# W1l ahead of the last piece of x, and the scale, flag and high-part steps two pieces later in a GraphSAGE kernel's head

### What is the reference?

```python
def sage_conv(x, edge_index, Wl, bl, Wr):
    src, dst = (edge_index[0], edge_index[1])
    agg = segment_sum(x[src], dst, num_segments=3125)
    cnt = segment_sum(ones, dst, num_segments=3125)
    agg = agg / jnp.maximum(cnt, 1.0)[:, None]
    return agg @ Wl.T + bl + x @ Wr.T
h = relu(sage_conv(x, edge_index, W1l, b1l, W1r))      # 256 -> 512
out = sage_conv(h, edge_index, W2l, b2l, W2r)          # 512 -> 256
return layernorm(x + out)
```

### What was edited?

The load of W1l is issued ahead of the last of the four pieces of x instead of behind it. In the plan of the head, steps M, P, S, D, O, L and J stand behind a piece that is two later than before. VectorE's own order is as it was. Pieces 0 to 5 are X and U of strip 1, 6 and 7 are T2 and T3, 8 and 9 X of strip 2, 10 to 13 its U, 14 and 15 X of strip 3, 16 to 19 its U, and 20 to 23 are T4 to T7.

```diff
--- before.py
+++ after.py
@@ -370,8 +370,8 @@
                 if s == 1:
                     rest += [("T", 2), ("T", 3)]
             rest += [("T", k) for k in range(4, WBANKS)]
-            after = {8: [("M", 0)], 10: [("P", 0)], 11: [("S", 0)], 12: [("D", 0)], 13: [("O", 0), ("S", 1)],
-                     15: [("L", 0), ("S", 2)], 17: [("J", 0), ("S", 3)], 19: [("S", 4)], len(rest) - 1: [("R", 1)]}
+            after = {10: [("M", 0)], 12: [("P", 0)], 13: [("S", 0)], 14: [("D", 0)], 15: [("O", 0), ("S", 1)],
+                     17: [("L", 0), ("S", 2)], 19: [("J", 0), ("S", 3)], 21: [("S", 4)], len(rest) - 1: [("R", 1)]}
             for i, piece in enumerate(rest):
                 plan.append(piece)
                 plan += after.get(i, [])
@@ -478,8 +478,9 @@
             for i, (a, b) in enumerate(XPIECES):
                 if i == XFIRST:
                     sp.wait_ge(gathered, 32)
+                if i == len(XPIECES) - 1:
+                    sp.dma_start(w1_in[:, 0], w1l.rearrange("(m p) f -> p m f", p=P)).then_inc(w_in[1], 16)
                 sprayed(x_in[:, a:b, :], node_rows(x, a * T, b - a), x_in_at[i])
-            sp.dma_start(w1_in[:, 0], w1l.rearrange("(m p) f -> p m f", p=P)).then_inc(w_in[1], 16)
             sp.dma_start(w2_in[:, 0], w2l.rearrange("(o p) h -> p o h", p=P)).then_inc(w_in[2], 16)
             sp.dma_start(w2_in[:, 1], w2r.rearrange("(o p) h -> p o h", p=P)).then_inc(w_in[3], 16)
             sp.dma_start(b2_row, b2l.partition_broadcast(P)).then_inc(b2_in, 16)
```

### What does the profiler show before the change?

The page is one execution under the profiler, slowest core; times in us unless marked ns, Lnnn a source line. Parts: engine busy times, 40 slices in busy tenths (PEclk is TensorE's granted clock), DMA queues, the critical chain, the costliest instruction groups (busy, mean ns, idle before and its releaser), DMA issues.

```text
span 529.4 us, 6738 instructions
## 1 busy us (share of the span) xinstructions
PE 503.7 (95%) x2619; PEld 286.0 (54%) x2619; DVE 256.6 (48%) x567; ACT 166.7 (31%) x312; POOL 47.1 (9%) x40
## 2 busy tenths in 40 slices
PE   3888789999999999999999999999999999999995
PEld 3554455445544544554445444545966666666665
DVE  4775666647754865576465344301142264233232
ACT  2357743432243334334423332211233032111111
POOL 5601103001200400030001000100000000000000
PEclk9989999999999999999999999999999999999999
DMA  6581181018231200210030003000549623211111
GB/s 161 109 196 27 34 341 69 0 31 297 58 152 45 71 0 21 75 31 1 23 94 1 0 19 81 19 10 25 142 128 334 238 75 90 59 50 43 55 39 40
DMA packets 23711, 43.45 MB, mean 82 GB/s; under 512 B 3280, under 2 KB 20810, under 8 KB 22907
## 3 DMA queue, kind: packets, MB, share of 16 engines
q1 hardware_dynamic: 21713, 41.53, 26.5%
q0 software_dynamic: 896, 0.90, 0.8%
q10 hardware_dynamic: 1066, 0.53, 0.3%
HBM read 24.85 MB, written 18.10 MB: 81 GB/s over the span
## 4 chain that ended last, share of the span: by engine, by line
PE 86%; DMA 6%; DVE 3%; ACT 3%; issue 1%; SPq 1%; POOL 0%; ACTq 0%; DVEq 0%
PE bank L1199 85%; DMA counts<-in_L_gnn_W1l 3%; DMA work<-z_rows 1%; ACT parts L1077 1%; DMA counts<-in_dst,counts 1%; ACT counts L1084 1%; DVE work L779 1%; DMA counts<-in_dst 1%; SPq L464 1%; DVE counts L801 1%; DVE parts L786 1%; DMA work<-in_src,chunk_index 0%; ACT counts L1062 0%; PE bank L1363 0%; ACT counts L1070 0%
## 5 line engine op out<-in xcount | busy, mean ns | idle before, releaser
L1199 PE MATMUL bank<-counts 128*128 128x500 f32 (+3 forms) x450 | 188.7, 551 | 4.1 <-ACT counts L1070 2.9
L1199 PE MATMUL bank<-counts,parts 125*128 125x500 f16 (+1 forms) x700 | 144.9, 351 | 1.3 <-ACT counts L1084 1.3
L779 DVE TENSOR_TENSOR work<-work 128x1024 f16<-128x1024 f16 (+4 forms) x164 | 108.5, 708 | 68.9 <-PE bank L1199 68.9
L1199 PE MATMUL bank<-parts,counts 125*125 125x512 f16 (+1 forms) x650 | 135.6, 371 | 0.9 <-DVE parts L786 0.9
L1084 ACT CAST counts<-bank 128x500 f16<-128x500 f32 (+1 forms) x157 | 89.5, 576 | 126.6 <-PE bank L1199 126.5
L1199 PEld LDWEIGHTS bank<-parts,counts 125*125 125x125 f16 x650 | 87.3, 136 | 49.2 <-DVE parts L786 1.8
L1199 PEld LDWEIGHTS bank<-counts 128*128 128x128 f32 (+1 forms) x450 | 75.7, 188 | 58.0 <-issue 48.6
L1199 PEld LDWEIGHTS bank<-counts,parts 125*128 125x128 f16 x700 | 61.5, 97 | 56.2 <-issue 2.9
L1199 PEld LDWEIGHTS bank<-work 128*128 128x128 f16 x625 | 48.3, 100 | 57.6 <-issue 39.1
L1199 PE MATMUL bank<-work 128*128 128x125 f16 x625 | 61.4, 222 | 3.5 <-ACT counts L1084 2.1
L1011 DVE SCALAR_TENSOR_TENSOR work<-bank,udegree,work 125x256 f32<-125x256 f32 x25 | 12.1, 483 | 77.0 <-PE bank L1199 55.0
(11 more groups left out here) (110 smaller groups left out, 210.9 us busy)
## 6 DMA issues: line engine op xcount, KB each, us to landing
counts_strips<-counts SPq DMA_DIRECT2D x2, 3125.0 KB, 12.8
counts<-counts_strips SPq DMA_DIRECT2D x1, 6250.0 KB, 22.1
z_rows<-counts SPq DMA_DIRECT2D x25, 120.0 KB
work<-z_rows SPq DMA_DIRECT2D x5, 600.0 KB
work<-residual_rows SPq DMA_DIRECT2D x25, 120.0 KB
out_dram<-work SPq DMA_DIRECT2D x25, 120.0 KB
xs<-in_x SPq DMA_DIRECT2D x6, 480.0 KB
residual_rows<-xs SPq DMA_DIRECT2D x5, 480.0 KB
```

Of the source, the lines that this page charges most:

```text
L779: return V.tensor_tensor(hot[:, at % 2, 0:pairs, :, 0:r], each, mine, ALU.is_equal)
L1199: return M.matmul(o, a, b, start=start, stop=stop)
```

### What were the times without the change?

| | |
|---|---|
| median of 3 runs | 531.66 us |
| the profiled execution, its own time | 531.27 us |
| its span in the profile | 529.4 us |
| TensorE busy (PE) | 503.7 us, 95% |
| VectorE busy (DVE) | 256.6 us, 48% |
| ScalarE busy (ACT) | 166.7 us, 31% |
| GpSimd busy (POOL) | 47.1 us, 9% |
| TensorE busy from 100 us to the end | 422.1 of 429.4 us |

### What was expected?

TensorE, busy almost without a gap after about 70 us, was taken to pass the head's gains or losses to the end one for one. The terms +0.3, +0.5 and +1.7 gave +2.5 us: 534.2 us, range 531.4 to 536.6.

### Faster or slower?

Slower: a run takes 1.2% more time than it did.

The kernel takes 538.24 us, the median of 5 runs (535.65 to 540.85), against 532.35 us for the kernel before beside it: 1.0120 times as long, with an interval of 1.0091 to 1.0149. It is slower by 5.9 us, and it lies above the range that was forecast. The execution profiled took 540.85 us, the slowest of the five, in a span of 539.0 us, 9.6 us over the 529.4 us of before.

A forecast was written before the change was run, and what follows sets the result against it.

The forecast's parts named there:

- the first term of the sum: Head, W1l loaded earlier: the 2.02 us won are spent again waiting for a hot batch, say +0.3 us.
- the wait for that batch: TensorE before the window at 39.92: batch held behind the last x piece's maximum; net -0.6 to +1 us, say +0.3.
- the wait for W1l: TensorE before the weight transposes: loading W1l earlier takes away a wait of 2.02 us.
- The delay of the piece: Last piece of x, landing at 34.49 before: lands behind W1l, up to 1.2 us later by estimate.
- The low clock: Behind TensorE's W1l wait, clock 0.66: perhaps removed by the earlier load, some 1.2 us won if the batch is in time.
- The scale's steps: Head: they stand among matmuls instead of transposes, and the batches behind them are held, about +0.5 us.
- The tail: Branch to aggregation start: branch two pieces later, ScalarE sets the pace; 13.5 us against 11.8, +1.7 us.
- ScalarE's pause: At the branch: ScalarE stops for 1.90 us, no longer covered by two sums and two windows.
- the work behind it: ScalarE after the branch: two high parts, four weight copies and five windows, about 7.0 us.
- The way in which it could have ended faster: Head: batch in time, 2.02 us and some 1.2 us of low clock won, branch costing nothing more: 528.5 us; faster 0.12.

### Why was the prediction wrong?

**The measured outcome and its main cause.** The kernel became slower by 1.2% (538.24 against 532.35 us) mainly because the last piece of x lands behind W1l, and VectorE's fixed order holds a batch that TensorE needs behind the maximum of that piece. TensorE then stands still for 5.50 us (4.78 us in a second profile of the same kernel), and the sum behind the pause runs at the lower clock, 3.65 us instead of 1.94. With that one batch made ahead of the maximum, and all else as in the change, the kernel took 532.40 us, 1.0023 times the kernel before, instead of 1.0120. With the loads reordered and the plan left alone it took 534.57 us, 1.0044, its span 3.4 us longer; with the plan shifted and the loads left alone, 533.64 us, 1.0040. By these two medians the parts cost about the same. That the late batch weighs more in the whole rests on the run that made it early and on the profiles, which show 4.45 and 5.49 us ahead of the old place of the branch and 1.75 and 1.85 us behind it.

**The direction and the mechanisms were right, the first term of the sum was mis-sized.** The forecast was +2.5 us, 534.2 us with a range up to 536.6. It named the wait for that batch and put it at "net between -0.6 and +1 us", +0.3. Measured at the end of piece 17, which is the last piece ahead of the old place of the branch, the load alone cost 3.70 us and the whole change 4.45 us in one profile and 5.49 in the other. Three things in that step failed:

- There was nothing to win by the wait for W1l. Before the change the batch was done at 39.87 us and the window that needs it started at 39.92, so any delay of the batch had to come through in full. It did: in the two profiles of the whole change that window started 3.18 and 2.39 us later, and the piece of x was 3.17 and 2.39 us later. The rest of the idle time, 2.3 of the 5.50 us and 2.4 of the 4.78, is only the time by which TensorE came early.
- The delay of the piece was taken as at most 1.2 us, the distance between the two landings of before (34.49 and 35.66). It was 1.95 us with the load alone, and 2.39 and 3.17 us with the whole change, of which 0.66 and 0.72 us are a later start of everything by the time that TensorE reached the transposes. That start varied from 0.3 us earlier to 1.6 us later over the kernels profiled, and no run ties it to the change. The distance between two landings that overlap is not the time that the earlier one costs the other: W1l is 512 KB, and the core's DMA moved some 200 GB/s here (196 to 204 from 28 to 34 us with the load alone), which by my estimate would be 2.6 us. The Trainium skill, "DMA: Bandwidth & Descriptors", section "Queues, rings and completion order", says that each DMA engine takes the descriptors of a queue in the order of their ring; the trace agrees, with W1l ahead and the piece at 36.44 us instead of 34.49. How much of the delay lies in the transfer and how much in the issue (SyncE ended that of the piece at 24.05 us instead of 21.54) no run separates.
- The low clock was counted only as something to be won. TensorE did win the transposes at full speed (0.60 us instead of 0.98), but it stood still longer afterwards, and ahead of a costlier stretch: the clock granted in 40 to 45 us was 0.50 with the load alone, the lower of the two levels, and the sum there took 3.55 us, 1.6 more than before. The Trainium skill, "TensorE: Matmul & The Clock Gate", section "Part 1: The HAM clock gate", says that the engine falls to 1.2 GHz after it was idle; the trace agrees, with 4.76 us of idle ahead of the 0.50.

**The scale's steps cost nothing, not +0.5 us.** With the plan alone shifted, the stretch from the first sum of strip 2 to the end of piece 17 took 16.39 us against 16.45. One wait of 1 us for a batch did appear (at 52.47 us in that run), but the steps that check the edges (D and O) now stand among the transposes, where TensorE waits for ScalarE anyway (0.94 us ahead of the sum before, 0.34 after).

**The tail, from the end of piece 17 to the start of the aggregation, was right in size, +1.7 us.** 13.5 us were forecast; the whole change showed 13.54 and 13.64, the plan alone 13.76, against 11.79 before. Its terms came out too: ScalarE's pause, put at 1.90 us, was 2.01 us in the first profile of the change, and the work behind it, put at about 7.0 us, was 6.93. The prediction put the longer tail to the branch alone; moving the branch alone gave 13.86 us, but moving the high parts alone (the scaling of x into fp16) gave 12.84. Behind the sums ScalarE is the engine that sets the pace, and a pause or a high part that reaches into that stretch makes it longer.

**The way in which it could have ended faster, 528.5 us if the batch came in time,** did not come true even when the batch was made in time (532.40 us). Piece 17 then ended at 57.24 us, as before, so the front had gained nothing: TensorE waited 0.95 us for ScalarE, 1.19 us for VectorE's edges and degrees and 1.01 us for a later batch, and one sum ran slowly (3.23 us). The tail was 1.73 us longer on top.

**What stays open.** The two parts measured alone multiply to 1.0084, the whole was 1.0120 and 1.0110. The profiles show where some of it lies: the later start (0.72 and 0.66 us), and a second stretch of low clock, in the aggregation in one profile (some 3.0 us: 28.65 us from its start to the taking of its sums, 25.64 before) and in the sum at 57.15 us in the other (1.3 us). Such a stretch also appeared with the branch alone later (two sums ahead of the branch, 1.5 us) and with the high parts alone later (in the aggregation, 1.4 us). Why it falls there, and how often, no run here settles. Nor is it clear why the branch alone cost 4.9 us by the medians (536.56 us, 1.0095, interval 1.0062 to 1.0128), more than the whole shifted plan that contains it (1.0040, interval 1.0010 to 1.0069, on another chip): its tail shows only 2.07 us. Against the branch as the main cause of the whole stand the two kernels that have it later as well and took only 1.0040 and 1.0023.

### What carries over to other kernels?

Moving a load forward moves every load behind it back; before doing it, list what waits for the piece that is pushed back, and everything that an engine's fixed order has put behind that wait, whether it needs the piece or not. If work that does not need it stands there, move that work ahead first. Work moved later in an engine's order is free only as long as it does not reach the stretch in which that engine sets the pace, and an idle time of a few microseconds on TensorE is to be priced with the slow matmuls that can follow it: here 4.8 to 5.5 us of idle added 1.6 to 1.7 us on one sum.

### What did the runs show of the hardware?

- At the branch ScalarE was idle for 1.90 to 2.23 us in all eight profiles, wherever the branch stood. TensorE was not so regular: 1.44 and 1.37 us at the branch in the kernel before and with the load alone; with the branch two pieces later 0.3 to 0.6 us at the branch and then 1.72 to 2.48 us in the middle of the second weight transpose behind it; and with the high parts alone moved no idle time at all there. The profile gives no releaser for these.
- The clock did not need a long wait to fall, and the same waits did not always bring it down. Of the sum that is piece 16 there are eight profiles. Behind waits of 1.01 and 0.33 to 0.34 us it took 3.23 us with the early batch and 3.28 us in the second profile of the whole change, but 1.94 us in the first profile of the whole change and with the plan alone. Behind waits of 0.92 and 0.94 us it took 1.94 us in the kernel before, with the load alone and with the high parts alone, but 2.56 us with the branch alone, and the sum behind it 2.81 us instead of 1.89.
- The first weight transpose behind the wait for W1l took 0.98 us after 2.02 us of idle in the kernel before, at a granted clock of 0.66 in 35 to 40 us. It took 0.66 us, at a clock of 1.00 in the same stretch, after 1.28 and 1.37 us of idle with the plan alone and the branch alone, and also after 2.24 us with the high parts alone.
